# Moments one step ahead of normalising in two convolution layers, and a quantised kernel made one layer earlier

**Profile.** One profiled execution on the slowest core, in us unless ns is written; L12 is line 12 of the kernel. 1 busy time (PEld: TensorE's weight loads), 2 busy tenths in 40 slices (PEclk: granted clock), 3 DMA queues, 4 the chain that ended last, 5 costly groups with the idle time before them and its releaser, 6 DMA issues. The chain is left out here.

```text
span 1281.6 us, 15329 instructions
## 1 busy us (share of the span) xinstructions
PE 1008.1 (79%) x4346; PEld 583.0 (45%) x4346; DVE 1006.9 (79%) x2454; ACT 586.7 (46%) x962; POOL 522.0 (41%) x433
## 2 busy tenths in 40 slices
PE   5598778887877788797785674549779599999996
PEld 4364433444434344343442211127656356666665
DVE  6443789989999999999988878945568778777862
ACT  0135556455465474474474443314316245555552
POOL 2001366646656646655655666621230122222200
PEclk9699989789889998798896856558858889999998
DMA  6000787988878878879779899912000000000000
GB/s 195 5 1 1 163 206 185 206 192 192 207 173 212 211 174 206 205 181 222 178 188 233 207 220 240 243 28 88 1 1 1 1 1 1 9 9 17 9 9 17
DMA packets 50768, 154.95 MB, mean 121 GB/s; under 512 B 10370, under 2 KB 12260, under 8 KB 50428
## 3 DMA queue, kind: packets, MB, share of 16 engines
q1 hardware_dynamic: 45904, 149.84, 48.8%
q10 hardware_dynamic: 4780, 4.13, 1.0%
HBM read 143.46 MB, written 10.49 MB: 120 GB/s over the span
## 5 line engine op out<-in xcount | busy, mean ns | idle before, releaser
L599 POOL TENSOR_TENSOR l1c_read<-l1c_state,l1c_c 128x512 f32<-128x512 f32 x256 | 329.5, 1289 | 286.9 <-DVE l1c_state L731 279.7
L731 DVE TENSOR_TENSOR_SCAN l1c_state<-l_dec_bank,l1c_inflow 128x512 f32<-128x512 f32 x256 | 310.4, 1213 | 9.1 <-ACT l_dec_bank L871 8.2
L871 ACT ACTIVATE l_dec_bank<-l1c_lanes,l1c_a_neg 128x510 f32<-128x510 f32 x256 | 175.8, 687 | 208.3 <-DVE l1c_state L731 105.5
L1065 PEld LDWEIGHTS l_fy_bank<-w_l0f_w,l0f_hidden 128*128 128x128 f32 x1024 | 136.1, 204 | 127.7 <-issue 114.6
L1065 PE MATMUL l_fy_bank<-w_l0f_w,l0f_hidden 128*128 128x128 f32 x1024 | 153.5, 296 | 47.8 <-DVE xt L749 47.5
L724 DVE TENSOR_TENSOR l1c_inflow<-l1c_lanes,l_b_bank 128x512 f32<-128x512 f32 x256 | 172.3, 673 | 21.8 <-DMA l1c_lanes<-scratch 20.2
L1057 PE MATMUL l_h_bank<-l0f_xc,w_l0f_w 128*128 128x512 f32 x256 | 156.4, 696 | 20.0 <-ACT l0f_hidden L889 20.0
L749 DVE SCALAR_TENSOR_TENSOR xt<-l_fy_bank,l0f_combine,xt 128x128 f32<-128x128 f32 x256 | 75.7, 336 | 62.0 <-PE l_fy_bank L1065 61.9
L1801 DVE SCALAR_TENSOR_TENSOR xt<-l_y_bank,l3c_combine,xt 128x128 f32<-128x128 f32 x256 | 72.0, 344 | 48.5 <-PE l_y_bank L1977 47.8
L889 ACT ACTIVATE l0f_hidden<-l_h_bank,w_l0f_b 128x512 f32<-128x512 f32 x128 | 86.7, 677 | 49.3 <-PE l_h_bank L1057 49.3
L994 PE MATMUL l_y_bank<-l1c_read,l1c_fold 128*32 128x512 f32 x512 | 86.0, 752 | 25.7 <-POOL l1c_read L599 25.7
(11 more groups left out here) (257 smaller groups left out, 1660.7 us busy)
## 6 DMA issues: line engine op xcount, KB each, us to landing
l1c_lanes<-scratch SPq DMA_DIRECT2D x256, 512.0 KB, 6.7
scratch<-l1c_delta SPq DMA_DIRECT2D x16, 512.0 KB, 3.1
xt<-in_x SPq DMA_DIRECT2D x8, 256.0 KB, 5.9
w_l0f_w<-in_l0f_w ACTq DMA_DIRECT2D x2, 1024.0 KB
out<-xt SPq DMA_DIRECT2D x8, 256.0 KB, 2.1
w_l3c_w<-in_l3c_w SPq DMA_DIRECT2D x3, 512.0 KB, 5.1
w_l1f_fc<-in_l1f_fc ACTq DMA_DIRECT2D x2, 256.0 KB, 2.8
w_l2c_fuse<-in_l2c_fuse SPq DMA_DIRECT2D x2, 256.0 KB, 2.9
```

Source lines behind the costliest of these rows:

```text
L599: nc.gpsimd.tensor_tensor(read[:, u % READS, :], state[:, u % STATES, :], c_all[:, group(u) % 2, :], ALU.mult).then_inc(read_done, 1)
L731: nc.vector.tensor_tensor_scan(state[:, u % STATES, :], dec_bank[u % 2][:], inflow[:, u % DEEP, :], 0.0, ALU.mult, ALU.add).then_inc(state ...
L871: nc.scalar.activation(images(dec_bank[u % 2][:]), images(lanes[:, u % RING, 0, :]), ACT.Exp, scale=a_neg[:, j:j + 1]).then_inc(decay_read ...
L1065: mm = nc.tensor.matmul(fy_bank[:, i * P:(i + 1) * P], hidden[:, (FT * e + f) % 4, i * P:(i + 1) * P], w["l0f_w2"][:, e, f, :], start=(f = ...
```

**Starting point.**

- median of 3 runs: 1287.5 us (1283.31 to 1288.72)
- profiled execution, its time: 1283.4 us
- profiled execution, span: 1281.6 us
- busy over the span: PE 79%, DVE 79%, ACT 46%, POOL 41%
- `layer0_conv`: from the start to 38.9 us
- `layer2_conv`: from 917.8 to 1007.3 us
- granted TensorE clock, 14 to 39 us: 1.00
- granted TensorE clock, 922 to 962 us: 0.50, with PE busy 10.04 of the 12 us from 940 to 952
- granted TensorE clock, 962 to 980 us: 0.83
- granted TensorE clock, 980 to 1000 us: 1.00

**Computes.**

```python
x = x + L0_conv(ln_c(x), W, b)            # three taps, grouped channels
...                                       # L0 experts, L1 mamba, L1 haar block
x = x + L2_conv(ln_c(x), ...)             # 1x1 conv f; an image mean g; kernels made of g; 5x5 and 3x3 taps on f; 1x1 fuse
t = t + L2_ffn(ln_t(t), kernel, bias, input_scale, kernel_scale)
...                                       # L3 experts, L3 haar block

def qdq(x, scale):
    return clip(x / scale, -448, 448).astype(float8_e4m3fn).astype(x.dtype) * scale

def L2_ffn(x, kernel, bias, input_scale, kernel_scale):
    return qdq(x, input_scale) @ qdq(kernel, kernel_scale) + bias.astype(bfloat16)
```

**Change tried.** In the two convolution layers the two calls in the step change places. The setup of the sixth block (`inverse`, `scale`, `bias16` and the rounded kernel) moves out of `layer23` into `layer2_conv`, behind the making of `shift` and ahead of the wait for the image mean. Its results get buffers that live for the whole program, and the waits on them in `layer23` go.

```diff
 # layer0_conv and layer2_conv (the latter without update)
                 def step(c, k):
+                    if has(c, 2):
+                        moments(c + 2, k)
                     if has(c, 1):
                         normalise(c + 1, 1 - k)
-                    if has(c, 2):
-                        moments(c + 2, k)
                     update(c, k)
 # layer2_conv
                 for n in range(2):
                     done(nc.vector.tensor_scalar(shift[:, sizes[n]], ...))
+                def set_quantised_kernel():
+                    core.wait_weights(ve, "l2f")
+                    scales = w["l2f_scales"]
+                    nc.vector.reciprocal(core.inverse[:], scales[:]).then_inc(scales_set, 1)
+                    nc.vector.tensor_tensor(core.scale[:], scales[:, 0:1], scales[:, 1:2], ALU.mult).then_inc(scales_set, 1)
+                    nc.vector.tensor_copy(core.bias16[:], w["l2f_bias"][:]).then_inc(scales_set, 1)
+                    nc.vector.tensor_copy(kernel_v[:], w["l2f_kernel"][:]).then_inc(kernel_set, 1)
+                    ve.wait_ge(kernel_set, 1)
+                    ve.wait_ge(scales_set, 3)
+                    quantise(nc, ve, kernel_v[:], kernel_power[:], core.inverse[:, 1:2], kernel_set, 1)   # four tensor_scalar
+                    ve.wait_ge(kernel_set, 5)
+                    nc.vector.tensor_tensor(kernel_v[:], kernel_v[:], kernel_power[:], ALU.add).then_inc(kernel_set, 1)
+                    ve.wait_ge(kernel_set, 6)
+                    nc.vector.tensor_tensor(core.kernel_q[:], kernel_v[:], kernel_power[:], ALU.subtract).then_inc(kernel_set, 1)
+                    ve.wait_ge(kernel_set, 7)
+
+                set_quantised_kernel()
                 ve.wait_ge(mean_ready, 1)
 # layer23
                 def step(c, k):
-                    if isinstance(c, int) and c == FIRST:
-                        set_scales()
 ...
                     if isinstance(c, int) and c == FIRST:
-                        set_kernel()
                         set_up()
 ...
                             if isinstance(c, int) and c == -1:
-                                pe.wait_ge(kernel_set, 7)
                                 pe.wait_ge(w_up_set, 2)
                             out_q(c + 1, 1 - k)
```

More of the change, by code:

```diff
@@ L1308, in layer1_ffn, with quantise @@
     haar_ffn(core, "l1f")
+LARGEST, SMALLEST, EXPONENT = 448.0, 2.0 ** -6, 0x7F800000
+ROUND = 1.5 * 2.0 ** 20
+def quantise(nc, ve, value, scratch, inverse_scale, step, count):
+    nc.vector.tensor_scalar(value, value, inverse_scale, LARGEST, ALU.mult, ALU.min).then_inc(step, 1)
+    ve.wait_ge(step, count + 1)
+    nc.vector.tensor_scalar(value, value, -LARGEST, None, ALU.max).then_inc(step, 1)
+    ve.wait_ge(step, count + 2)
+    nc.vector.tensor_scalar(scratch.bitcast(U32), value.bitcast(U32), EXPONENT, None, ALU.bitwise_and
+                            ).then_inc(step, 1)
+    ve.wait_ge(step, count + 3)
+    nc.vector.tensor_scalar(scratch, scratch, SMALLEST, ROUND, ALU.max, ALU.mult).then_inc(step, 1)
 def layer2_conv(core):
@@ L1329, in layer2_conv @@
         g_mean = core.sbuf(ctx, "l2c_g_mean", [P, 1])
+        kernel_v = core.sbuf(ctx, "l2f_kernel_v", [P, C])
+        kernel_power = core.sbuf(ctx, "l2f_kernel_power", [P, C])
+        scales_set, kernel_set = core.sems(ctx, "l2f", "scales_set kernel_set")
         w_sum = core.sbuf(ctx, "l2c_w_sum", [P, 2])
@@ L1631, in layer23 @@
     FIRST, LOOP, LAST = -2, range(2, 6), NC + 1
-    LARGEST, SMALLEST, EXPONENT = 448.0, 2.0 ** -6, 0x7F800000
-    ROUND = 1.5 * 2.0 ** 20
     fc1, fc1_b, fc2, fc2_b = (w[f"l3f_{n}"] for n in ("fc1", "fc1_b", "fc2", "fc2_b"))
@@ L1639, in layer23 @@
         qc = core.sbuf(ctx, "l2f_qc", [P, 2, CTOK], BF16)
[L1640 to L1645, removed]
+        kernel_q, bias16, inverse, scale = core.kernel_q, core.bias16, core.inverse, core.scale
         xn = core.sbuf(ctx, "l3c_xn", [P, 2, CT, C])
@@ L1657, in layer23 @@
         y_bank, up_bank = [y0, y1], [up0, up1]
-        setup, kernel_set, q_xn_ready, q_step, rounded, q_ready, q_turned, out_ready, biased, q_added = core.sems(
-            ctx, "l2f", "setup kernel_set xn_ready q_step rounded q_ready turned out_ready biased added")
+        q_xn_ready, q_step, rounded, q_ready, q_turned, out_ready, biased, q_added = core.sems(
+            ctx, "l2f", "xn_ready q_step rounded q_ready turned out_ready biased added")
         xn_ready, turned, logits_ready, h1_ready, hidden1_ready, h2_ready, hidden2_ready, y_ready, added = core.sems(
@@ L1709, in finish @@
                                             ).then_inc(q_ready, 1)
-                    pool.wait_ge(setup, 3)
                     nc.gpsimd.tensor_tensor(chunk_of(c), chunk_of(c), bias16[:].unsqueeze(1).to_broadcast([P, CT, C]), ALU.add
@@ L1728, in _ @@
             def _(ve):
-                core.wait_weights(ve, "l2f")
                 core.wait_weights(ve, "l3f")
                 core.wait_weights(ve, "const")
[L1732 to L1758, removed]
                 def set_up():
@@ L1773, in quantise_x @@
                     ve.wait_ge(q_xn_ready, CT * c + CT)
-                    ve.wait_ge(setup, 3)
-                    quantise(qxn[:, k, :, :].rearrange("p t c -> p (t c)"), power[:, k, :], inverse[:, 0:1], q_step, 4 * c)
+                    quantise(nc, ve, qxn[:, k, :, :].rearrange("p t c -> p (t c)"), power[:, k, :], inverse[:, 0:1], q_step, 4 * c)
                 def add_q(c):
@@ L2056, in program @@
         core.ones = core.sbuf(ctx, "ones", [P, 2])
+        core.kernel_q = core.sbuf(ctx, "kernel_q", [P, C], BF16)
+        core.bias16 = core.sbuf(ctx, "bias16", [P, C], BF16)
+        core.inverse = core.sbuf(ctx, "inverse", [P, 2])
+        core.scale = core.sbuf(ctx, "scale", [P, 1])
         core.scratch = nc.dram_tensor("scratch", (2, P, 2, CTOK), F32).ap()
```

**Forecast.** Three short stretches closed by barriers lie on the path: VectorE bounds the first layer, TensorE the third after the swap. Gains of 2.05 + 4.2 + 1.8 = 8 us give 1279.5 us; predicted 1279 us, between 1272 and 1284.

**Effect.** Faster: a run takes 0.61% less time than it did.

| | before | after |
|---|---|---|
| median | 1287.32 us (9 runs, 1282.35 to 1293.78) | 1279.24 us (9 runs, 1276.43 to 1280.43) |
| ratio of the times | | 0.9939 (95% interval 0.9919 to 0.996) |
| profiled execution, its time | 1283.4 us | 1279.54 us |
| profiled execution, span | 1281.6 us | 1277.7 us |

A forecast was written before the change was run, and what follows sets the result against it.

The forecast's parts named there:

- Third layer, forecast 4.2 us: Third layer: TensorE's six waits before its transposes, 0.79 us each chunk, sum to 4.5 us; 4.2 us taken as gain.
- late second chunk: Third layer: the second chunk is normalised after extra moments, which costs about 0.3 us.
- TensorE as the new bound: Third layer: with the swap TensorE's own 3.9 us a chunk becomes the bound, VectorE running up to two chunks ahead.
- First layer, forecast 2.05 us: First layer: VectorE is the bound; its five waits of 0.41 us for GpSimd's power go, 2.05 us.
- Rounding of the kernel, forecast 1.8 us: Last block: product no longer waits, 1.5 us, plus 0.3 us for the scales; free in its new place.
- A faster clock: Third layer: denser TensorE work may bring clock 1.00 sooner, making VectorE the bound, 3 to 6 us more; four in ten.
- lean to the fast side: Forecast time: leans slightly for the faster clock, 1279 us predicted where the terms gave 1279.5.
- The long second block as the way to no gain: Second block, some 800 us: starts 2 us earlier, another phase of clock and transfers; 1% more gives 8 us back, 1288 us.

**Why the forecast was right, and which of its terms were off.**

The forecast was 1279 us (1272 to 1284) and the kernel took 1279.24 us. The main cause of the gain is the third layer's swap: up to its first tap that layer fell from 44.1 to 38.8 us, and with this swap alone the kernel took 1278.1 us against 1286.82 (ratio 0.9941, 0.9915 to 0.9966). The first layer's swap gave 1.9 us and the earlier rounding 1.7, as traces show; each alone is too small for the times to show (ratios 0.9988 and 0.9999, both intervals around 1).

That forecast and time agree to 0.3 us is luck. The interval of the ratio, 0.9919 to 0.996, is 5.2 to 10.4 us, and the traces put the three parts at 8.9 us together where the forecast had 8. What the runs bear out is where the gains lie and which is the largest; that one was put 1.1 us too low.

**Third layer, forecast 4.2 us, measured 5.3 to 5.4.** The forecast took the idle time of TensorE ahead of its transposes, 0.79 us, as the surplus of the step and 3.9 us as TensorE's own step. The step fell from 4.69 to 3.75 us, by 0.94 us, five times, and once by 0.69 where the idle time had been 0.56. The missing 0.15 us is overlap by the rows, though no run tried it alone. In the full pipeline TensorE's next transposes begin before its last sums end: the transposes start at 932.20 and 935.95, with their weight load from 935.74 on, and the sums between them, from 934.22 on, last 1.87 us, so to 936.09. In the old order the sums were long over when the normalised chunk came. A further 0.3 us had been charged for a late second chunk; it wasn't late, its transposes begin 2.45 us after the first one's in both traces.

**Its cause was half told.** The forecast said that VectorE was late because it waited for GpSimd's power. VectorE's old step was 1.5 us of moments, 1.21 us of that wait and a normalising of 1.97 us that takes 1.11 when GpSimd is quiet. With GpSimd's bias add left out of the old order, the wait stayed at 1.20 us, the normalising fell to 1.11 us, and the layer became as short as with the swap (38.72 us). With both, it was 38.81 us. So VectorE's step stood 0.94 us over TensorE's 3.75, and the stretch (0.86 us) and the wait (1.21 us) were each worth about that much. That taking away the stretch was enough is measured. That taking away the wait alone would have been enough is an estimate (4.69 less 1.21 is 3.48 us, under 3.75); no run did it. The swap does both at once: it hides the power and it lets the bias add run beside the moments, which it doesn't stretch (0.86 us in both orders). The Trainium skill has the rule: in the page "SBUF — State Buffer", section "Who interferes with whom", VectorE and GpSimd share one pair of ports, which an instruction of either holds to its end, and a `tensor_scalar` can be of the kind that needs it. The trace agrees: 1.97 against 1.11 us for the normalising, and of its four instructions one took 1.21 us, just past the end of GpSimd's add, and the others about 0.33.

**TensorE as the new bound, right.** With half of its sums left out the step fell to 2.90 us and the layer to 32.8 us; VectorE alone needs 2.54 us (normalisings at 926.85 and 929.39 us in that trace), less than the 2.8 to 3.0 that the forecast gave it for the case of a faster clock.

**First layer, forecast 2.05 us, measured 1.9.** The forecast counted five waits of VectorE for GpSimd's power, 0.41 us each. VectorE's step fell from 3.82 to 3.32 us, so by 0.50 (three steps so, and one by 0.69), 2.2 us in all. The last two updates of x took 0.3 us of it back: in the new order both wait for TensorE's products, by 1.21 and 1.71 us. In the profiled pair only 0.82 us of it shows, because TensorE's first products ran slowly for longer, and the first update of x began at 14.92 us instead of 13.85. Over eight traces the stretch after that update is 25.34 to 25.37 us with the old order and 23.46 to 23.48 with the new. The update began late, at 14.56 us or later, in two of the four traces with the old order and in all four with the new; whether the swap has a part in that is open.

**Rounding of the kernel, forecast 1.8 us, measured 1.7.** The start of the last block fell from 12.4 to 10.7 us with this part alone. The forecast took the whole distance of 1.5 us between the columns and the product as gain; 0.1 us of it stays in the new order. In the third layer the moved work used 2.1 of the 5.24 us that VectorE had waited for the image mean, and cost 0.1 us there; its steps took 0.23 to 0.29 us instead of up to 1.30, and GpSimd's last bias add was over before them.

**A faster clock, which the forecast gave four chances in ten, didn't come.** TensorE became busy without a gap in the third layer, and the granted clock stayed at 0.50. The lean to the fast side for it, half a microsecond, was made good by the larger swap. In the taps behind it the clock did rise sooner in the profiled pair, 3.9 us after the first tap instead of 6.2, and they were 1.2 us shorter. But with the first layer's swap, the third layer's and the earlier rounding all in place and half of TensorE's sums left out, it rose after 6.7 us, so this can't be put down to the change.

**The long second block as the way to no gain.** It was the right place to fear: the two blocks between the touched layers varied from 878 to 886 us over eight traces. But they did so with either order (878.56 to 884.08 us with the first layer as before, 878.18 to 885.66 with its swap), so a cost of the change, if there is one, is lost in that spread. The spread took 4.8 us from the pair of traces and nothing that can be seen from the medians.

**What to carry to other kernels.**

An idle time in brackets isn't the surplus of a step: compare the distance of two like instructions with the sum of what the slower engine really needs, since overlap comes back when the wait goes. Look at the mean duration of an instruction beside its duration elsewhere, too: a stretched one is a wait that no view of waits lists. Here it took the stretch and the wait together to make the layer long: with the stretch gone, the wait of 1.20 us was still there and cost nothing. Where the untouched part of a kernel varies by 8 us and the change is worth 9, stretches cut at fixed instructions show in one trace what ten runs hardly show.

**What the runs showed of the hardware.**

The granted clock didn't follow TensorE's busy share. By stretch (us busy and instructions of each engine, then granted clock, DMA share and GB/s), after, in the third layer and in the taps:

```profile
925.90:951.00 25.10, 25.01 (x109) 18.20 (x109) 17.90 (x92) 5.62 (x10) 16.41 (x15) 0.50 0.00 1
...
960.50:963.00 2.50, 1.94 (x5) 1.61 (x6) 2.48 (x7) 1.68 (x5) 0.00 (x0) 0.50 0.00 0
963.00:965.00 2.00, 2.00 (x8) 1.65 (x7) 2.00 (x6) 1.10 (x3) 0.00 (x0) 0.66 0.00 0
965.00:966.00 1.00, 1.00 (x6) 0.89 (x5) 1.00 (x4) 0.91 (x4) 0.00 (x0) 1.00 0.00 0
```

The clock had fallen from 1.00 to 0.50 while TensorE stood idle for 5.38 us before the layer's first transposes. From these on TensorE was busy for 25.01 of 25.10 us with transposes, squeezing products and sums, and stayed at 0.50, which is 1.2 GHz; some 4 us after the taps began it had 1.00, 2.4 GHz. The Trainium skill, in "TensorE: Matmul & The Clock Gate", section "What's actually happening", gives a busy engine the full clock; here a busy engine by the profile's count did not get it for 25 us, and the measurement decides. What sets the two stretches apart wasn't tried. The same rise came later in before, about 6 us after its first tap:

```profile
965.00:967.00 2.00, 2.00 (x6) 1.55 (x6) 2.00 (x6) 0.80 (x2) 0.00 (x0) 0.50 0.00 0
967.00:968.00 1.00, 1.00 (x4) 0.82 (x3) 1.00 (x3) 0.47 (x2) 0.00 (x0) 0.50 0.00 0
968.00:969.00 1.00, 1.00 (x6) 0.79 (x6) 1.00 (x4) 0.76 (x3) 0.00 (x0) 0.94 0.00 0
```

So the taps took 45.66 us before and 44.49 after. Over the eight traces the rise came 3.4 to 6.7 us after the first tap, and the taps took 44.28 to 45.90 us, longer the later it came. It doesn't follow the change: with the rounding moved alone the taps took 44.28 us, with the first layer's swap alone 45.69, and with the whole change and half of TensorE's sums left out 45.90. What sets the moment wasn't tried.

At the start of the program the products of the first layer (L260) last up to 0.76 us each and later 0.38, while the profile's clock says 1.00 for both. Before, 14 of them lie in the stretch from 12 to 15 us, after only 9:

```profile
12.00:15.00 3.00, 3.00 (x14) 2.58 (x14) 1.00 1.04 431
```

```profile
12.00:15.00 3.00, 3.00 (x9) 2.33 (x8) 1.00 1.02 423
```

The products took twice as long while the column stood at 1.00. What slowed them isn't shown, but a clock column without a change in it isn't proof there that TensorE ran at one speed; durations have to be looked at beside it.
